# Feed-forward stage: low halves on VectorE alone, two high halves by ScalarE from PSUM, the fifth tile's product unsplit

### Which function is being tuned?

```python
mask = (x_bd[..., MARK_AX] >= 0.5) & (x_bd[..., OP_MUL] >= 0.5)
x_ge = ...                       # 8 positions x 160 features, from four nibbles and op_val
h = x_ge
for i in range(7):               # W[i] is 160 x 160
    h = jnp.einsum('bspd,ed->bspe', h, W[i]) + b[i]
    if i < 6:
        h = jax.nn.relu(h)
res_lo = jnp.clip(jnp.round(h[..., 0, RESULT]), 0, 15)
res_hi = jnp.clip(jnp.round(h[..., 1, RESULT]), 0, 15)
out = x_bd.at[..., OUTPUT_LO:OUTPUT_LO + 16].add(2.0 * one_hot(res_lo) * m)   # and so for res_hi
```

### What was edited?

`act_lo` is made by VectorE for tiles 0 to 3, and GpSimd makes none. `act_hi` of tiles 1 and 3 is made by ScalarE, which applies bias and ReLU to the same PSUM tile a second time and writes fp32r; tiles 0 and 2 are still rounded by VectorE. The fifth tile is no longer split: its product with the 32x32 corner of the weights (block diagonal) is one plain fp32 matmul with `act_f` and weights kept whole in `W5`, in place of three fp32r ones. `Whi` and `Wlo` lose those columns.

```diff
-WCOLS = 2 * P
+WCOLS = P
...
-        self.W5 = sb("W5", [P, MID, P + 32])
+        self.W5 = sb("W5", [P, MID, 2 * P + 32])
...
-        act_hi = sb("act_hi", [P, 2, 5, 512], F32R)
-        act_lo = sb("act_lo", [P, 2, 5, 512], F32R)
+        act_hi = sb("act_hi", [P, 2, 4, 512], F32R)
+        act_lo = sb("act_lo", [P, 2, 4, 512], F32R)
...
-        DVE_LO, POOL_LO = (0, 2, 4), (1, 3)
+        DVE_HI, ACT_HI = (0, 2), (1, 3)
...
+            def split_tile(s, L, g):
+
+                if g in DVE_HI:
+                    dve.wait_ge(act_relu, s * (TILES5 * LAYERS) + (TILES5 * L + g + 1))
+                    nc.vector.tensor_copy(act_hi[:, L % 2, g], act_f[:, L % 2, g]).then_inc(dve_hi, 1)
+                    dve.wait_ge(dve_hi, s * (len(DVE_HI) * MID) + (len(DVE_HI) * L + DVE_HI.index(g) + 1))
+                else:
+                    dve.wait_ge(act_hi_made, s * (len(ACT_HI) * MID) + (len(ACT_HI) * L + ACT_HI.index(g) + 1))
                 nc.vector.tensor_tensor(act_lo[:, L % 2, g], act_f[:, L % 2, g],
                                         act_hi[:, L % 2, g].bitcast(F32), ALU.subtract).then_inc(dve_lo, 1)
 
             def split(s, L):
 
-                for g in range(TILES5):
-                    round_tile(s, L, g)
-                    if g in DVE_LO:
-                        rest_tile(s, L, g)
+                for g in range(4):
+                    split_tile(s, L, g)
...
                     nc.scalar.activation(act_f[:, L % 2, g], ps_main[g][:, :], ACT.Relu,
                                          bias=fb[:, col:col + 1]).then_inc(act_relu, 1)
+                    if L < LAYERS - 1 and g in ACT_HI:
+                        nc.scalar.activation(act_hi[:, L % 2, g], ps_main[g][:, :], ACT.Relu,
+                                             bias=fb[:, col:col + 1]).then_inc(act_hi_made, 1)
...
                 for g in range(4):
                     rest_from_main(g)
-                split_ready(4)
-                product(ps_main[4][:, :], slice(P, 2 * P), 4, False, True).then_inc(pe_layer, 1)
+                nc.tensor.matmul(ps_main[4][:, :], W5[:, w, P:2 * P], act_f[:, src, 4],
+                                 start=False, stop=True).then_inc(pe_layer, 1)
...
-            def rest_tiles(s, L):
-
-                for g in POOL_LO:
-                    pool.wait_ge(dve_hi, s * (TILES5 * MID) + (TILES5 * L + g + 1))
-                    nc.gpsimd.tensor_tensor(act_lo[:, L % 2, g], act_f[:, L % 2, g],
-                                            act_hi[:, L % 2, g].bitcast(F32), ALU.subtract).then_inc(pool_lo, 1)
-
             def body(s, u, coming):
-                for L in range(1, LAYERS - 1):
-                    rest_tiles(s, L)
-                with coming():
-                    rest_tiles(s + 1, 0)
                 pool.wait_ge(rec_used, s + 2)
```

More of the change, by code:

```diff
@@ L860, in stage3_ffn @@
         dve_lo = sem("dve_lo")
-        pool_lo = sem("pool_lo")
+        act_hi_made = sem("act_hi_made")
         pe_y = sem("pe_y")
@@ L1053, in split_ready @@
                 def split_ready(g):
[L1055 to L1058, removed]
+                    pe.wait_ge(dve_lo, s * (4 * MID) + (4 * w + g + 1))
                 def main(g, start):
@@ L1071, in rest_from_main @@
                 def rest_from_main(g):
-                    nc.tensor.matmul(ps_main[4][32 * g:32 * g + 32, :], W5[:, w, P:P + 32], act_f[:, src, g],
+                    nc.tensor.matmul(ps_main[4][32 * g:32 * g + 32, :], W5[:, w, 2 * P:2 * P + 32], act_f[:, src, g],
                                      start=True, stop=False)
@@ L1150, in _ @@
             nc.gpsimd.memset(oc[:, :, :], 0.0).then_inc(oc_free, 1)
-            steps(nc.gpsimd, lambda: rest_tiles(0, 0), body)
+            steps(nc.gpsimd, lambda: pool.nop(), body)
 def build(nc, xs, pct, se, K, temp, bias, W1, Wm, W5, W7, fb, dft, band, w16, row, tri, ident, sel, iota, out):
@@ L1211, in ffn_layout @@
     Wm = np.zeros((P, MID, WCOLS), W.dtype)
-    W5 = np.zeros((P, MID, P + 32), W.dtype)
+    W5 = np.zeros((P, MID, 2 * P + 32), W.dtype)
     for w in range(MID):
@@ L1217, in ffn_layout @@
             W5[32 * g:32 * g + 32, w, 0:P] = t[P:, 0:P]
-            Wm[32 * g:32 * g + 32, w, P + 32 * g:P + 32 * g + 32] = t[P:, P:]
-        W5[:, w, P:] = t[0:P, P:]
+            W5[32 * g:32 * g + 32, w, P + 32 * g:P + 32 * g + 32] = t[P:, P:]
+        W5[:, w, 2 * P:] = t[0:P, P:]
     W7 = np.zeros((P, P + 32), W.dtype)
```

### What does the profiler show before the change?

One profiled execution on the slowest core, in us unless ns is written; L12 is line 12 of the kernel. 1 busy time (PEld: TensorE's weight loads), 2 busy tenths in 40 slices (PEclk: granted clock), 3 DMA queues, 4 the chain that ended last, 5 costly groups with the idle time before them and its releaser, 6 DMA issues. The chain is left out here.

```text
span 1628.8 us, 32122 instructions
## 1 busy us (share of the span) xinstructions
PE 1411.2 (87%) x9643; PEld 1241.5 (76%) x9643; DVE 1115.8 (69%) x2563; ACT 660.8 (41%) x1322; POOL 677.0 (42%) x1648
## 2 busy tenths in 40 slices
PE   4777787849999999999999999999999964797774
PEld 3566666649999999999999999999999962443332
DVE  1322222227999999999999999999999853765653
ACT  1222222213455545545554554555455432443332
POOL 2000000001555555555655555565555553434443
PEclk9899989979999999999999999999999985998887
DMA  9999999950222121122212112221211110000000
GB/s 378 427 427 428 430 429 428 427 161 32 75 72 75 65 79 66 69 76 71 72 65 78 65 66 77 68 75 65 78 65 53 41 39 23 8 6 3 7 3 3
DMA packets 58747, 210.65 MB, mean 129 GB/s; under 512 B 9412, under 2 KB 12176, under 8 KB 46288
## 3 DMA queue, kind: packets, MB, share of 16 engines
q1 hardware_dynamic: 47360, 172.36, 27.2%
q10 hardware_dynamic: 5200, 33.62, 5.2%
q0 software_dynamic: 6144, 4.14, 0.9%
HBM read 138.79 MB, written 73.07 MB: 130 GB/s over the span
## 5 line engine op out<-in xcount | busy, mean ns | idle before, releaser
L186 PE MATMUL s1b<-pg,cg 128*128 128x256 f32 x1024 | 246.0, 402 | 91.4 <-DVE cg L137 82.4
L186 PEld LDWEIGHTS s1b<-pg,cg 128*128 128x128 f32 x1024 | 204.2, 202 | 132.9 <-ACT stage L212 53.5
L419 PE MATMUL ps_kx<-xThi,Khi 128*128 128x256 f32 x1024 | 284.3, 278 | 4.5 <-DVE xTlo L671 4.4
L421 PE MATMUL ps_kx<-xThi,Klo 128*128 128x256 f32 x1024 | 284.0, 277 | 0.0
L420 PE MATMUL ps_kx<-xTlo,Khi 128*128 128x256 f32 x1024 | 283.9, 277 | 0.0
L137 DVE TENSOR_TENSOR cg<-xg,se 128x2048 f32<-128x2048 f32 x32 | 73.3, 2292 | 233.8 <-DMA pg<-in_pct_dram 219.2
L419 PEld LDWEIGHTS ps_kx<-xThi,Khi 128*128 128x128 f32 x1024 | 193.8, 189 | 4.9 <-DVE xTlo L671 4.9
L420 PEld LDWEIGHTS ps_kx<-xTlo,Khi 128*128 128x128 f32 x1024 | 193.5, 189 | 0.0
L421 PEld LDWEIGHTS ps_kx<-xThi,Klo 128*128 128x128 f32 x1024 | 193.5, 189 | 0.0
L578 ACT ACTIVATE o<-h,sh,sc 128x512 f32<-128x512 f32 x128 | 97.4, 808 | 233.2 <-POOL sh L808 233.2
L212 ACT COPY stage<-s1b 128x512 f32<-128x512 f32 x128 | 65.7, 599 | 258.6 <-PE s1b L186 258.6
(11 more groups left out here) (133 smaller groups left out, 3323.0 us busy)
## 6 DMA issues: line engine op xcount, KB each, us to landing
pg<-in_pct_dram SPq DMA_DIRECT2D x32, 2048.0 KB, 27.9
xg<-in_xs_dram SPq DMA_DIRECT2D x32, 1024.0 KB, 22.9
spec<-stage ACTq DMA_DIRECT2D x64, 512.0 KB, 8.4
xt<-spec SPq DMA_DIRECT2D x64, 512.0 KB, 3.7
out_dram<-o SPq DMA_DIRECT2D x64, 512.0 KB, 2.8
recs<-rec POOLq DMA_DIRECT2D x16, 160.0 KB, 16.5
recs<-rec,idx POOLq DMA_INDIRECT x128
Kf<-in_K_dram SPq DMA_DIRECT2D x1, 1024.0 KB, 23.3
```

What stands on the lines that cost most here:

```text
L186: last = nc.tensor.matmul(bank[(b % 2) * 4 + m // 2][:, m % 2, :], cg[:, b % 2, m * 2 + h, :], pg[:, b, m * 2 + h, :], start=(h == 0), sto ...
L419: nc.tensor.matmul(out_ap, whi, mhi, start=(j == 0), stop=False)
L421: last = nc.tensor.matmul(out_ap, wlo, mhi, start=False, stop=(j == n - 1))
```

### How long did it take before?

| what | value |
|---|---|
| time, median of 3 runs | 1632.62 us (1632.53 to 1633.69) |
| profiled execution, its own time | 1630.61 us |
| profiled execution, span | 1628.8 us |
| TensorE busy over the span | 87% |
| VectorE / ScalarE / GpSimd busy | 69% / 41% / 42% |
| feed-forward stage | from about 1366 us to the end |
| busy in it, 1504 to 1553 us (one step): TensorE | 37.56 of 49 us |
| the same, VectorE / ScalarE / GpSimd | 29.44 / 20.28 / 21.65 us |
| start of the fifth tile's product in two successive layers | 1533.14 and 1539.10 us |
| ScalarE, one `act_f` of 128x512 | 690 ns mean, 0.605 us apart when back to back |
| VectorE, one `act_lo` of 128x512 | 691 ns least, 1635 ns median |
| GpSimd, one `act_lo` of 128x512 | 1382 ns median |
| VectorE, `act_hi` of 128x512 | 0.38 us each in a pair |

### What happened to the run time?

Change in run time: -2.6%.

The changed kernel takes 1589.47 us (median of 4 runs, 1587.51 to 1592.03) against 1632.57 us before: ratio 0.9735, 95% interval 0.9718 to 0.9752. That is 43.1 us less. The profiled execution of it took 1592.03 us and has a span of 1590.2 us; that of before has 1628.8 us.

A forecast was written before the change was run, and what follows sets the result against it. In the feed-forward stage TensorE was taken to bound between step boundaries, GpSimd at them. Removing 44 + 7 = 51 us and adding 10 us gave 1632.6 - 51 + 10 = 1592 us, 8 times in 10 between 1584 and 1602.

The forecast's parts named there:

- The stall: At step boundaries of the feed-forward stage, TensorE no longer waits for GpSimd's low halves behind the scatters: 44.1 us removed.
- The lower clock after the stall: TensorE's slower matmuls for 3.6 us behind each boundary's stall go too: about 1.8 us a boundary, 7 us in all.
- The fifth tile's product as one plain fp32 matmul: On TensorE in each feed-forward layer, the plain product costs 0.16 us more than three matmuls: 4 us in 25 layers.
- ScalarE's two passes ahead of the copy of `y`: At each step's end TensorE waits for two more ScalarE passes of 0.6 us: 1.2 us a step, 6 us in five.
- VectorE and ScalarE stay hidden in a layer: VectorE's subtractions at 0.69 us make 3.5 us a layer, ScalarE's seven passes 4.3, under TensorE's 6: no added time.
- The forecast's way to slower: Subtractions stay at 1.64 us, VectorE needs 7.3 us a layer, ScalarE's second pass joins its chain: about 1650 us; slower, chance 0.03.

### Why was the prediction right, and which terms were mis-sized?

The change gained 43.1 us, 1632.57 to 1589.47; 1592 was forecast, with 1584 to 1602 as the range. The main cause is the one that was forecast: with two of the five low halves of a layer on GpSimd, TensorE stood still for 10.76, 11.33, 10.77 and 11.28 us, 44.1 in all, at the four boundaries between steps, because GpSimd's next low half was queued behind eight scatters (one every 1.28 us) and the wait for the last of them to land. With only the scatters spread, two behind each of the next step's layers, and every subtraction left on its engine, that idle time fell to 2.4 us and the kernel took 1584.7 us. With the low halves alone moved to VectorE it took 1577.2 us.

Term by term, by the two profiled executions (38.6 us apart). A layer's time here is the distance between the starts of the same matmuls in two successive layers; layer 1 of a step holds the boundary, with the end of the step before, and layer 2 held the stall:

- **The stall, forecast to give 44 us.** Right: 44.1 us, all gone.
- **The lower clock after the stall, forecast to give 7 us back.** This is the term that was most mis-sized. Before, layer 2 of a step took 18.41, 19.89, 18.56 and 19.92 us; less an inner layer's 5.96 and the stall, 1.69 + 2.60 + 1.83 + 2.68 = 8.8 us were lost to the clock. After, layer 1 took 12.57, 14.13, 15.70 and 15.71 us; over the undisturbed 12.57 that is 0 + 1.56 + 3.13 + 3.14 = 7.8 us lost. So 1.0 us came back in this execution, not 7. The prediction took the stall for the only thing that the lower clock could follow; the changed kernel makes another pause there, 1.65 us for the copy of `y`, and the clock fell after three of these four.
- **The fifth tile's product as one plain fp32 matmul, forecast to cost 0.16 us a layer.** Right: 6.12 against 5.96 us, 0.16 x 25 = 4 us. With the three fp32r matmuls put back, layers took 5.96 us again, the stage 3.5 us less, and the kernel 1588.8 us, which the medians alone don't tell from 1589.5. The Trainium skill's page "FP8 and Floating Point Precision", section "TensorE Precision Notes", says that true fp32 makes four passes through the array, high by high, high by low, low by high and low by low. The trace roughly agrees: one fp32r matmul takes 0.23 us at full clock, so an estimate for four passes, from the page's four and this 0.23, is 0.92 us, and it is 1.05 to 1.07 us from the plain product to what follows. The forecast made this up of 0.86 us and a switch of 0.2 us; no run shows the two apart, and the sum of the two is what was measured.
- **ScalarE's two passes ahead of the copy of `y`, forecast to cost 6 us.** Right in kind, too large in size as a wait: TensorE's wait for the copy grew from 0.68 to 1.65 us, 0.97 and not 1.2, and at four boundaries and not five, as the last step has no next one: 3.9 us. But they also cause the clock loss after, which the forecast did not charge to them. With the high halves back on VectorE the wait was 0.68 us, the clock full at every boundary, and the kernel took 1581.8 us, 7.6 less than the changed one.
- **VectorE and ScalarE stay hidden in a layer.** Right: inner layers take TensorE's 6.12 us throughout, but for the one with the next step's transposes, 6.99 us, 6.84 before. VectorE's subtraction went from 1635 to 693 ns, as forecast. The Trainium skill's page "SBUF — State Buffer", section "Who interferes with whom", says that a VectorE instruction with two SBUF inputs contends with a GpSimd instruction that reads SBUF, since its second input comes through the interface that they share. The trace agrees: 1635 ns beside GpSimd's subtractions, 693 without them. It is not what the gain came from: before, with subtractions of 1635 ns, inner layers took 5.96 us, and with the low halves alone moved and subtractions of 692 ns they took 5.96 us as well. With the scatters spread and subtractions of 1637 ns the kernel was faster than the changed one; that it took 7.5 us more than with the low halves moved (1584.7 and 1577.2) may be in part these subtractions and in part the scatters among GpSimd's low halves.

The sum is 44.1 + 1.0 - 4 - 3.9 = 37.2 us of the 38.6; of the rest, 1.0 us is the first layer of the first step (12.83 us from the first transposes to the eight matmuls before, 11.82 after; it was 11.6 to 12.8 in the other kernels, and what sets it stays open) and 0.4 us a layer of 6.34 in that step where an inner layer took 5.96. The forecast was 51 us gained less 10 us added, 41. The clock's term was 6.0 us too large and ScalarE's 2.1, and 1.4 us were gained outside the sum, so 38.6 us were found; the median execution takes 2.6 us less than the profiled one. That 1592 lies so near to 1589.5 is therefore in part luck: errors of opposite sign, on top of a stall that was read rightly.

The forecast's way to slower, about 1650 us, had VectorE's subtractions stay at 1.64 us without GpSimd's; they took 0.69.

### What carries over to other kernels?

Look at what an in-order engine does ahead of a small piece of work that another engine waits for: a block of slow issues with a wait for their landing, in front of a 1.4 us subtraction, cost 44 us here, and reordering that one engine's program was enough. When one part of a change removes the bottleneck, price the other parts alone: here the move of the low halves alone gives 1577.2 us and the whole 1589.5, since TensorE, which bounds the stage then, pays for the longer product and for ScalarE's two passes ahead of a copy. An added microsecond in TensorE's wait may cost more than itself, as matmuls behind it can run at the lower clock: 3.9 us of added wait came with 7.8 us of clock here.

### What did the runs show of the hardware?

TensorE's clock after short pauses was not expected. Behind a wait of 0.68 us for the copy of `y` it stayed full at all 16 boundaries in the traces of four kernels (the one before, with the scatters spread, with the low halves alone moved, and the changed one with its high halves back on VectorE); behind a wait of 1.65 us it fell at three of four boundaries in the changed kernel and at three of four with the fifth tile split again, for 1.5 to 3.1 us of lost time each. In both, what TensorE did before and after the pause was the same at every boundary, so this alone does not say which case falls. The two kernels whose clock fell also have the widest spread between executions, 4.5 us each (1587.5 to 1592.0 and 1584.7 to 1589.2), against 1.0 us with the low halves alone moved; but with the high halves back it is 3.3 us, so the spread by itself is weak evidence.
